# A four-layer fused kernel: the turning of x3 one step later, the routing behind the o gate, and the routing weights turned in the tile that uses them

## The chip, the cores and the metric

The kernel runs on one core of a Trainium2 chip. The core has five engines with a queue of instructions each: TensorE (PE; its weight loads are PEld), VectorE (DVE), ScalarE (ACT), GpSimd (POOL) and SyncE (SP). Each engine works through its own queue in order, and engines wait for one another by semaphores. The metric is the time on the device in microseconds (us); lower is better.

## What is computed

The input x is 2 x 2048 tokens of 128 features, in float32. Four layers follow one another, each added to its input and then normalised over the features:

```python
x = _layernorm(x + linear_attention(x))          # 16 heads, chunks of 128 tokens
x = _layernorm(x + int8_linear(x))               # x quantised by one scale for all of x
x = _layernorm(x + gated_recurrence(x))          # x2 -> x3
x = _layernorm(x + mixture_of_experts(x))        # x3 -> out

# gated recurrence: c = f*c + i*z along the tokens, y = o * tanh(layer_norm(c)*ln_w + ln_b)
# mixture: 8 experts of 176 hidden units, two chosen for each token, and a shared part of 352
router = xf @ Wg
top_logits, idx = jax.lax.top_k(router, K)
w = zeros.at[arange, idx].add(softmax(top_logits))
h = silu(xf @ W1[e]) * (xf @ W2[e]);  y = sum over e of (h @ W3[e]) * w[:, e]
y = y + (silu(xf @ Ws1) * (xf @ Ws2)) @ Ws3
```

## The kernel before, in words

The 4096 tokens are 8 tiles of 512. Attention runs first for all tiles (0 to about 180 us), since the int8 layer needs one scale over everything. Then the other three layers run in a software pipeline. A tile of the mixture is 14 blocks of 128 hidden units (`NJ` = 14): first the `SHARED` = 3 blocks of the shared part, then 11 routed blocks. A block has an up part (`up`: six matmuls of 512 columns into a gate bank `ps_g` and a value bank `ps_u`), a middle part (`block_silu` on ScalarE, `block_product` on VectorE, `block_high` on ScalarE, `block_low` on GpSimd) and a down part (`down`: three matmuls into bank 5). The up part runs three blocks ahead of the down part (`AHEAD` = 3).

`moe_tile(t, ...)` stands in every engine's program and loops over j = 0 to 13. Between the blocks of tile t it places, by step numbers 2j and 2j + 1, the work on later tiles: `recur(t+2, step)` (int8 product, its norm, the four gates, the cell), `quantise(t+3, step)`, and `emit(t+1, step)` (norm of the cell, x3 and routing). The step numbers alone set where something stands in each engine's queue, and nothing is sorted while it runs. The ramp (`ramp`) is the same for tiles 0 and 1, in an order written out by hand.

The steps that matter here, before the change:

- `recur`: gates f, i, z, o on TensorE at steps 15, 17, 19, 21, each followed one step later by its tanh on ScalarE (each gate product also waits for the tanh of the gate before it, since they share bank 6). VectorE makes `iz` at step 20 and the scan `cell` at step 21. TensorE turns the cell at step 24, and VectorE takes its `stats` behind that. GpSimd makes the shift and rstd at step 25, ScalarE `c_norm` at step 0 of the next tile, and the int8 product `bank<-w8T,xqT` (step 2) of the tile after waits for `c_norm`, as it writes the same bank.
- `emit`: x3 is normed on ScalarE at steps 13 and 14. TensorE turns it at step 15 (`bank<-ident,x`), ScalarE and VectorE split it into `x3T_hi` (16) and `x3T_lo` (17), and TensorE makes the router's logits (18.5). `route` on VectorE has three parts (19, 22, 23) around a tanh on ScalarE (`tanh_arg`, 21). TensorE turns the weights `w_units` at 25, and ScalarE copies them to `w_bc` at 26.
- All turned tiles of `emit` pass through bank 7 (`ps_b`), one after the other.
- `block_product` of the first routed block (j = `SHARED`) waits for `w_bc`: `gu` = value bank times `w_bc`, then `hid` = `gu` times the gate bank, in which silu was done in place.
- `finish_norm` on ScalarE (j = 10, 11, from tile 1 on) norms the output rows of the tile before, `x<-y_moe`, in two halves.

## Time and profile before

| | us |
|---|---|
| median of 3 runs | 532.29 (530.65 to 533.07) |
| the profiled execution, its own time | 529.39 |
| span of its profile | 527.4 |
| PE busy | 483.8 (92%) |
| DVE busy | 407.0 (77%) |
| ACT busy | 321.6 (61%) |
| POOL busy | 307.6 (58%) |

The span is the time from the first to the last recorded instruction, and 2.0 us of the execution lie outside it. Matmuls overlap in the pipeline, so PE's busy time is not what it costs to issue them. Line numbers such as L1516 are those of the kernel before.

### The profile page before, as it was taken

Reading aid. Unit: us, or ns where it says so; the run is one execution under the profiler, and the core shown is the slowest. Engines: PE = TensorE matmul, PEld = TensorE weight load, DVE = VectorE, ACT = ScalarE, POOL = GpSimd, SP = SyncE. Lnnn points to the kernel's source line nnn. Section 1 sums busy time; section 2 is a strip of 40 time slices with the busy share of each in tenths; the row PEclk is TensorE's granted clock in tenths of the full one; section 3 lists DMA queues with packets and bytes.
Section 4 is the critical chain, followed back from the end, with each engine's and each line's share of the span. In section 5 each row is a group of like instructions: output and inputs, shape, how many; then the busy total and the mean of one; then the engine's idle time right before and its main releaser. Section 6 shows DMA issues by size and latency. Waiting matters only on the chain. (4 is left out here: it accounts for less than half of the span.)

```text
span 527.4 us, 12278 instructions
## 1 busy us (share of the span) xinstructions
PE 483.8 (92%) x4123; PEld 389.2 (74%) x4123; DVE 407.0 (77%) x1077; ACT 321.6 (61%) x702; POOL 307.6 (58%) x416
## 2 busy tenths in 40 slices
PE   7999999999998779799999899999899999999994
PEld 6888888888887556577777677777677777677783
DVE  3688777777788775696797797797797797888685
ACT  4556666666652264566757666767757757756553
POOL 6846346356355031575676666766667667567553
PEclk9999999999999799999999999999999999999998
DMA  5700000000000000000000000000000000000001
GB/s 137 181 24 21 3 22 22 3 22 3 2 2 3 0 1 1 1 2 0 2 1 1 22 1 1 22 1 1 21 1 2 20 2 1 22 0 1 21 1 40
DMA packets 15075, 8.33 MB, mean 16 GB/s; under 512 B 1603, under 2 KB 15014, under 8 KB 15014
## 3 DMA queue, kind: packets, MB, share of 16 engines
q1 hardware_dynamic: 15014, 7.56, 5.4%
q8 instruction: 33, 0.54, 0.4%
q14 instruction: 28, 0.23, 0.2%
HBM read 5.46 MB, written 2.10 MB: 14 GB/s over the span
## 5 line engine op out<-in xcount | busy, mean ns | idle before, releaser
L1033 POOL TENSOR_TENSOR hid_lo<-hid,hid_hi 128x512 fp32r<-128x512 f32 (+1 forms) x111 | 143.8, 1297 | 96.8 <-ACT hid_hi L727 93.3
L1534 DVE TENSOR_TENSOR gu<-bank0to,w_bc 128x512 f32<-128x512 f32 x88 | 60.6, 689 | 31.4 <-PE bank0to L1660 29.6
L1656 PE MATMUL bank0to<-x3T_hi,w_hi 128*128 128x512 f32 (+1 forms) x192 | 78.5, 409 | 0.0
L1660 PE MATMUL bank0to<-x3T_lo,w_hi 128*128 128x512 f32 (+1 forms) x192 | 75.9, 395 | 0.1
L1657 PE MATMUL bank0to<-x3T_hi,w_lo 128*128 128x512 f32 (+1 forms) x192 | 75.7, 394 | 0.0
L727 ACT ACTIVATE hid_hi<-hid 128x512 fp32r<-128x512 f32 (+1 forms) x112 | 69.9, 624 | 7.3 <-DVE hid L1542 6.0
L1538 DVE TENSOR_TENSOR hid<-gu,bank0to 128x512 f32<-128x512 f32 x64 | 44.0, 688 | 20.4 <-ACT bank0to L716 18.7
L716 ACT ACTIVATE bank0to<-bank0to 128x512 f32<-128x512 f32 x64 | 37.6, 588 | 29.5 <-PE bank0to L1660 29.4
L1141 DVE TENSOR_TENSOR scores<-bank0to,causal_spans 128x1280 f32<-128x1280 f32 x32 | 47.6, 1487 | 9.2 <-PE bank0to L1729 9.1
L1656 PE MATMUL bank<-hid_hi,w_hi 128*128 128x512 f32 (+1 forms) x112 | 44.8, 400 | 0.0
L1660 PE MATMUL bank<-hid_lo,w_hi 128*128 128x512 f32 (+1 forms) x112 | 44.4, 396 | 0.1
L1657 PE MATMUL bank<-hid_hi,w_lo 128*128 128x512 f32 (+1 forms) x112 | 44.3, 395 | 0.0
L1768 PE MATMUL bank<-scores,v_own 128*36 128x128 f32 (+4 forms) x1024 | 43.6, 237 | 0.0
L1768 PEld LDWEIGHTS bank<-scores,v_own 128*36 128x36 f32 (+1 forms) x1024 | 40.0, 115 | 4.1 <-issue 1.0
L1660 PEld LDWEIGHTS bank0to<-x3T_lo,w_hi 128*128 128x128 f32 (+1 forms) x192 | 35.8, 187 | 9.3 <-DVE x3T_lo L1464 0.5
L1657 PEld LDWEIGHTS bank0to<-x3T_hi,w_lo 128*128 128x128 f32 (+1 forms) x192 | 36.0, 187 | 7.4
L1656 PEld LDWEIGHTS bank0to<-x3T_hi,w_hi 128*128 128x128 f32 (+1 forms) x192 | 35.9, 187 | 7.5 <-ACT x3T_hi L695 0.2
L526 ACT ACTIVATE v_own<-v_tok 32x128 f32<-32x128 f32 x120 | 38.0, 317 | 2.9
L1729 PE MATMUL bank0to<-qT,k_heads 32*128 32x128 f32 (+3 forms) x1024 | 35.0, 273 | 2.8 <-POOL k_heads L884 2.8
L1729 PEld LDWEIGHTS bank0to<-qT,k_heads 32*128 32x128 f32 x1024 | 31.5, 186 | 7.8 <-POOL k_heads L884 3.8
L992 POOL TENSOR_TENSOR rstd<-var_eps,minus_half 128x4 f32<-128x4 f32 x27 | 30.0, 1110 | 4.0
L539 ACT ACTIVATE numT<-bank 100x256 f32<-100x256 f32 x32 | 12.3, 384 | 25.9 <-PE bank L1768 25.9
(256 smaller groups left out, 1110.0 us busy)
## 6 DMA issues: line engine op xcount, KB each, us to landing
x_cur<-in_L_attn_x_dram SPq DMA_DIRECT2D x8, 256.0 KB, 2.9
out_dram<-x SPq DMA_DIRECT2D x7, 256.0 KB, 2.3
w_ff<-in_L_ffn_W_dram SPq DMA_DIRECT2D x2, 704.0 KB, 5.7
w_ff<-in_L_ffn_W_dram SPq DMA_DIRECT2D x8, 88.0 KB, 4.2
w_ff<-in_L_ffn_Ws_dram SPq DMA_DIRECT2D x2, 176.0 KB, 6.6
w_nat<-in_L_attn_W_dram SPq DMA_DIRECT2D x1, 256.0 KB, 3.4
out_dram<-x SPq DMA_DIRECT2D x2, 128.0 KB, 1.8
w_raw<-in_L_ffn_weight_int_dram SPq DMA_DIRECT2D x1, 128.0 KB, 3.5
```

Of the source, the lines that this page charges most:

```text
L526: nc.scalar.activation(v_own[p][32 * r:32 * r + 32, :, QUADS * b:QUADS * (b + 1), r, 0:D], v_tok[p][32 * b:32 * b + 32, :, r::4, 0:D], ACT ...
L716: nc.scalar.activation(ps_g[j % 3][:], ps_g[j % 3][:], ACT.Silu).then_inc(s["silu_ready"], 1)
L727: nc.scalar.activation(hid_hi[b][0:m], hid[b][0:m], ACT.Copy).then_inc(s["hi_ready"], 1)
L1033: nc.gpsimd.tensor_tensor(hid_lo[b][0:m], hid[b][0:m], hid_hi[b][0:m].bitcast(F32), ALU.subtract)\
L1141: nc.vector.tensor_tensor(scores[c % 2][:], ps_scores, causal_spans[:].unsqueeze(1).to_broadcast([P, QUADS, SCORES]), ALU.mult).then_inc(s ...
L1534: nc.vector.tensor_tensor(gu[j % 2][:], ps_u[j % 2][:], w_bc[p][:], ALU.mult)\
L1538: nc.vector.tensor_tensor(hid[b][:], gu[j % 2][:], ps_g[j % 3][:], ALU.mult)\
L1656: nc.tensor.matmul(o, w1, x_hi, start=first, stop=False)
L1657: nc.tensor.matmul(o, w0, x_hi, start=False, stop=False)
L1660: return nc.tensor.matmul(o, w1, x_lo, start=False, stop=last)
L1729: ins = nc.tensor.matmul(ps_scores[:, g, at:at + span], k_heads[p][rows, 4 * n + b, :, :].rearrange("p r j -> p (r j)"), qT[p][rows, end - ...
L1768: ins = nc.tensor.matmul(ps_numT[64 * (g % 2):64 * (g % 2) + cols, end - size:end], v_own[p][:, n, :, :, :].rearrange("p q r d -> p (q r d ...
```

## The change

x3 is turned at step 17 in place of 15, behind the i gate; its two halves come at 18 and 19, and the logits at 20.5. `route` part 0 runs at step 21 and parts 1 and 2 together at 23, and `tanh_arg` at 22. The weights are turned at step 28, which is in tile t itself, at j = 0 behind `down(t, 0)`. ScalarE's copy follows `block_high` at j = 0. The first routed block multiplies the value bank by silu first (silu goes to SBUF for it) and by `w_bc` second. In the ramp the steps are renumbered.

```diff
@@ -236,7 +236,7 @@
             return ps_a2 if t == 1 else pb[6]
 
         FILL = {("amax", 7): 3, ("x1 0", 7): 4, ("x1 1", 7): 17, (1, 2): 3, (0, 21): 4, (1, 12): 4, (1, 15): 2, (1, 17): 3, (1, 19): 3,
-                ("out", 15): 4}
+                ("out", 17): 4}
 
         def x1T_bank(t):
             return pb[7] if t < 3 else pb[6]
@@ -294,16 +294,16 @@
             second(17, 18)
             out(10, 11, 13, 14)
             second(19)
-            out(15, 16, 17)
+            out(17, 18, 19)
             up_first()
             second(20, 21, 22)
-            out(18.5, 19)
+            out(20.5, 21)
             begin(0)
-            out(21, 22, 23)
+            out(22, 23)
             begin(1)
             second(24, 25)
             begin(2)
-            out(25, 26)
+            out(28)
 
 
         s = {n: sem(n) for n in (
@@ -688,16 +688,16 @@
                     if not (isinstance(t, int) and t < 2):
                         act.wait_ge(s["ymoe_ready"], t - 1)
                     layer_norm(2, t, step - 13, lambda n: x3[p][:, n, :], lambda n: ps_b[:, P * n:P * n + P])
-                elif step == 16:
+                elif step == 18:
                     act.wait_ge(s["x3T_ps"], t + 1)
                     if not (isinstance(t, int) and t < 2):
                         act.wait_ge(s["u_ps"], NJ * (t - 1))
                     nc.scalar.activation(x3T_hi[p][:], ps_b[:], ACT.Copy).then_inc(s["x3hi_ready"], 1)
-                elif step == 21:
+                elif step == 22:
                     act.wait_ge(s["arg_ready"], t + 1)
                     act.wait_ge(s["route_step"], ROUTE * t)
                     nc.scalar.activation(tanh_arg[:], arg[:], ACT.Tanh, scale=0.5).then_inc(s["targ_ready"], 1)
-                elif step == 26:
+                elif step == 28:
                     act.wait_ge(s["wT_ps"], t + 1)
                     if not (isinstance(t, int) and t < 2):
                         act.wait_ge(s["gu_ready"], NJR * (t - 1))
@@ -708,7 +708,7 @@
                 n = NJ * t + j
                 m = units(j)
                 act.wait_ge(s["g_ps"], n + 1)
-                if j < SHARED:
+                if j <= SHARED:
                     if not (isinstance(n, int) and n < 2):
                         act.wait_ge(s["hid_ready"], n - 1)
                     nc.scalar.activation(silu_g[j % 2][0:m], ps_g[j % 3][0:m], ACT.Silu).then_inc(s["silu_ready"], 1)
@@ -785,6 +785,8 @@
                             block_high(t + 1, 1 - p, ahead - NJ - 1)
                     elif ahead == NJ:
                         block_high(t, p, NJ - 1)
+                    if j == 0 and t:
+                        emit(t, p, 28)
                     if t + 2 < NT:
                         recur(t + 2, p, 2 * j + 1)
                     if not last:
@@ -1456,15 +1458,18 @@
                         norm_var(2, t, LN_EPS)
                 elif step == 13 and norm_at_once(2, t):
                     norm(2, t, lambda n: x3[p][:, n, :], lambda n: ps_b[:, P * n:P * n + P], subs=(0, 1))
-                elif step == 17:
+                elif step == 19:
                     dve.wait_ge(s["x3T_ps"], t + 1)
                     dve.wait_ge(s["x3hi_ready"], t + 1)
                     if not (isinstance(t, int) and t < 2):
                         dve.wait_ge(s["u_ps"], NJ * (t - 1))
                     nc.vector.tensor_tensor(x3T_lo[p][:], ps_b[:], x3T_hi[p][:].bitcast(F32), ALU.subtract)\
                       .then_inc(s["x3lo_ready"], 1)
-                elif step in (19, 22, 23):
-                    route(t, (19, 22, 23).index(step))
+                elif step == 21:
+                    route(t, 0)
+                elif step == 23:
+                    route(t, 1)
+                    route(t, 2)
 
             def route(t, part):
 
@@ -1528,9 +1533,14 @@
                 if n >= 4:
                     dve.wait_ge(s["hi_ready"], n - 3)
                     dve.wait_ge(s["lo_ready"], n - 3)
-                if j >= SHARED:
-                    if j == SHARED:
-                        dve.wait_ge(s["wT_ready"], t + 1)
+                if j == SHARED:
+                    dve.wait_ge(s["silu_ready"], n + 1)
+                    nc.vector.tensor_tensor(gu[j % 2][:], ps_u[j % 2][:], silu_g[j % 2][:], ALU.mult)\
+                      .then_inc(s["gu_ready"], 1)
+                    dve.wait_ge(s["gu_ready"], NJR * t + 1)
+                    dve.wait_ge(s["wT_ready"], t + 1)
+                    nc.vector.tensor_tensor(hid[b][:], gu[j % 2][:], w_bc[p][:], ALU.mult).then_inc(s["hid_ready"], 1)
+                elif j > SHARED:
                     nc.vector.tensor_tensor(gu[j % 2][:], ps_u[j % 2][:], w_bc[p][:], ALU.mult)\
                       .then_inc(s["gu_ready"], 1)
                     dve.wait_ge(s["gu_ready"], NJR * t + j - SHARED + 1)
@@ -1954,12 +1964,12 @@
                     for n in range(SUB):
                         ins = turn(ps_b[:, P * n:P * n + P], y_lstm[:, P * n:P * n + P])
                     ins.then_inc(s["yl_ps"], 1)
-                elif step == 15:
+                elif step == 17:
                     pe.wait_ge(nm_r[2], SUB * (t + 1))
                     for n in range(SUB):
                         ins = turn(ps_b[:, P * n:P * n + P], x3[p][:, n, :])
                     ins.then_inc(s["x3T_ps"], 1)
-                elif step == 18.5:
+                elif step == 20.5:
                     pe.wait_ge(s["x3hi_ready"], t + 1)
                     pe.wait_ge(s["x3lo_ready"], t + 1)
                     pe.wait_ge(s["router_ready"], 1)
@@ -1971,7 +1981,7 @@
                         ins = nc.tensor.matmul(ps_b[:, o:o + EXPERTS], x3T_lo[p][:, tok], w_router_2[:, 0, :],
                                                start=False, stop=True)
                     ins.then_inc(s["logit_ps"], 1)
-                elif step == 25:
+                elif step == 28:
                     pe.wait_ge(s["route_step"], ROUTE * (t + 1))
                     for n in range(SUB):
                         ins = turn(ps_b[:, P * n:P * n + P], w_units[:, n, :, :].rearrange("p e u -> p (e u)"))
@@ -2049,6 +2059,8 @@
                     if not last:
                         emit(t + 1, 1 - p, 2 * j + 0.5)
                     down(t, p, j)
+                    if j == 0 and t:
+                        emit(t, p, 28)
                     if j == 2 and t:
                         finish(t - 1)
                     if t + 2 < NT:
```

The names in the rows below: `cell_0`, `iz` and `carry` belong to the recurrence of tile t + 2, `logits` to `arg` and `in_order` to `w2x` to the routing of tile t + 1, `x<-y_moe` to the output of tile t - 1, and `hid<-silu_g` is a block of the shared part.

VectorE in moe tile 2, steps 20 to 23, before, from `iz`:

```order
L1382 SCALAR_TENSOR_TENSOR iz<-tanh_i,tanh_z 128x512
L1534 TENSOR_TENSOR gu<-bank0to,w_bc 128x512
L1538 TENSOR_TENSOR hid<-gu,bank0to 128x512
L1390 SCALAR_TENSOR_TENSOR cell_0<-f_gate,carry,iz 128x512
L1399 COPY carry<-cell_0 128x1
L1502 TENSOR_TENSOR in_order<-at_least,rev_index 128x32
L1504 SCALAR_TENSOR_TENSOR score_e<-above,in_order 128x32
L1507 MAX sorted_s<-score_e 128x8 x4
L1509 TENSOR_TENSOR chosen<-score_e,sorted_s 128x32
L1542 TENSOR_TENSOR hid<-silu_g,bank0to 128x512
L1513 SCALAR_TENSOR_TENSOR w2x<-tanh_arg,chosen 128x32
L1516 TENSOR_SCALAR w_units<-w2x 128x512
```

and after, from `cell_0`:

```order
L1392 SCALAR_TENSOR_TENSOR cell_0<-f_gate,carry,iz 128x512
L1401 COPY carry<-cell_0 128x1
L1492 TENSOR_REDUCE logits<-bank 128x32
L1496 MAX sorted_l<-logits 128x8 x4
L1498 TENSOR_TENSOR two_largest<-sorted_l 128x4
L1499 TENSOR_TENSOR at_least<-logits,sorted_l 128x32
L1500 TENSOR_TENSOR above<-logits,sorted_l 128x32
L1502 SCALAR_TENSOR_TENSOR arg<-logits,two_largest 128x32
L1552 TENSOR_TENSOR hid<-silu_g,bank0to 128x512
L1507 TENSOR_TENSOR in_order<-at_least,rev_index 128x32
L1509 SCALAR_TENSOR_TENSOR score_e<-above,in_order 128x32
L1512 MAX sorted_s<-score_e 128x8 x4
```

Part 0 of the routing (`logits` to `arg`) stood just ahead of `iz` and now stands behind the scan and ahead of the next tile's first block (`hid<-silu_g`). Part 1 (`in_order` to `chosen`) stood ahead of that block and now follows it, with part 2 (`w2x`, `w_units`) behind; the next row on this engine is the cell's `stats` in both, and it belongs to `cell_0`.

ScalarE in the same tile, from the `hid_hi` of j = 10 to the first blocks of the next tile, before:

```order
L727 ACTIVATE hid_hi<-hid 128x512
L699 ACTIVATE tanh_arg<-arg 128x32
L650 ACTIVATE tanh_o<-bank,gate_bh 128x512
L596 ACTIVATE x<-y_moe,shift,rstd 128x128 x2
L714 ACTIVATE silu_g<-bank0to 128x512
L727 ACTIVATE hid_hi<-hid 128x512
L714 ACTIVATE silu_g<-bank0to 128x512
L727 ACTIVATE hid_hi<-hid 128x512
L704 ACTIVATE w_bc<-bank 128x512
```

and after:

```order
L727 ACTIVATE hid_hi<-hid 128x512
L650 ACTIVATE tanh_o<-bank,gate_bh 128x512
L699 ACTIVATE tanh_arg<-arg 128x32
L596 ACTIVATE x<-y_moe,shift,rstd 128x128 x2
L714 ACTIVATE silu_g<-bank0to 128x512
L727 ACTIVATE hid_hi<-hid 128x512
L714 ACTIVATE silu_g<-bank0to 128x512
L727 ACTIVATE hid_hi<-hid 128x512
```

`tanh_arg` has moved behind `tanh_o`. It still stands ahead of the second half of `x<-y_moe` and of the `silu_g` of the next tile's first block. The copy `w_bc` is gone from this place; it now stands at j = 0 of the next tile, behind `c_norm` and a `silu_g` and `hid_hi`.

## Rows read from the trace of the kernel before

**Rows 1.** Waits of the matmul engine, 222 to 520 us: total us, times, longest.

```profile
PE bank L1652 <- ACT x L596: 5.8, 13, 0.7
PE bank L1652 <- DVE w_units L1516: 3.1, 5, 0.8
```

**Rows 2.** Timeline of TensorE, one tile: start us, us, instruction, [idle before, releaser].

```profile
318.26 0.39 PE L1656 MATMUL bank<-x2T_hi,wT_hi 128*128 128x512 f32 x1
...
319.76 0.66 PE L1652 MATMUL bank<-ident,x 128*128 128x128 f32 x4 [0.64 <-ACT x L596]
...
322.35 0.40 PE L1656 MATMUL bank<-x2T_hi,wT_hi 128*128 128x512 f32 x1
...
324.45 0.17 PE L1969 MATMUL bank<-w_router,x3T_hi 128*128 128x16 f32 x1
...
325.26 0.47 PE L1656 MATMUL bank<-hid_hi,w_hi 128*128 128x512 f32 x1
...
334.91 0.65 PE L1652 MATMUL bank<-ident,w_units 128*128 128x128 f32 x4 [0.15 <-DVE w_units L1516]
...
339.99 0.38 PE L1869 MATMUL bank<-w8T,xqT 128*128 128x128 bf16 x4 [0.24 <-ACT c_norm L596]
```

**Rows 3.** Timeline of ScalarE, the same tile.

```profile
320.62 0.70 ACT L629 ACTIVATE tanh_f<-bank,gate_bh 128x512 f32<-128x512 f32 x1
...
326.93 0.69 ACT L644 ACTIVATE tanh_z<-bank,gate_b 128x512 f32<-128x512 f32 x1 [1.86 <-PE bank L1660]
...
329.72 0.69 ACT L650 ACTIVATE tanh_o<-bank,gate_bh 128x512 f32<-128x512 f32 x1 [0.18 <-PE bank L1660]
330.31 0.87 ACT L596 ACTIVATE x<-y_moe,shift,rstd 128x128 f32<-128x128 f32 x2
331.08 0.58 ACT L714 ACTIVATE silu_g<-bank0to 128x512 f32<-128x512 f32 x1
...
338.33 1.51 ACT L596 ACTIVATE c_norm<-bank,shift,rstd 128x128 f32<-128x128 f32 x4
```

**Rows 4.** Timeline of VectorE, the same tile.

```profile
325.98 0.22 DVE L1487 TENSOR_REDUCE logits<-bank 128x32 f32<-128x64 f32 x1
...
326.98 1.28 DVE L1495 TENSOR_TENSOR above<-logits,sorted_l 128x32 f32<-128x32 f32 x1
...
328.29 0.68 DVE L1382 SCALAR_TENSOR_TENSOR iz<-tanh_i,tanh_z 128x512 f32<-128x512 f32 x1
...
330.21 1.76 DVE L1390 TENSOR_TENSOR_SCAN cell<-f_gate,carry,iz 128x512 f32<-128x512 f32 x1
...
332.08 0.18 DVE L1502 TENSOR_TENSOR in_order<-at_least,rev_index 128x32 f32<-128x32 f32 x1
...
333.61 0.67 DVE L1542 TENSOR_TENSOR hid<-silu_g,bank0to 128x512 f32<-128x512 f32 x1
...
334.77 0.88 DVE L1298 BATCH_NORM_STATS2 stats<-bank 128x6 f32<-128x128 f32 x4
```

**Rows 5.** Timeline of GpSimd, the same tile.

```profile
326.91 1.31 POOL L1033 TENSOR_TENSOR hid_lo<-hid,hid_hi 128x512 fp32r<-128x512 f32 x1
```

**Rows 6.** Timeline of VectorE, the two tiles before it.

```profile
246.90 0.18 DVE L1495 TENSOR_TENSOR above<-logits,sorted_l 128x32 f32<-128x32 f32 x1
...
251.69 0.19 DVE L1504 SCALAR_TENSOR_TENSOR score_e<-above,in_order 128x32 f32<-128x32 f32 x1
...
254.20 0.88 DVE L1298 BATCH_NORM_STATS2 stats<-bank 128x6 f32<-128x128 f32 x4
...
291.78 1.25 DVE L1504 SCALAR_TENSOR_TENSOR score_e<-above,in_order 128x32 f32<-128x32 f32 x1
```

**Rows 7.** Timeline of TensorE, the int8 products of the next layers' tiles, first to last.

```profile
259.41 0.38 PE L1869 MATMUL bank<-w8T,xqT 128*128 128x128 bf16 x4 [0.22 <-ACT c_norm L596]
...
300.06 0.38 PE L1869 MATMUL bank<-w8T,xqT 128*128 128x128 bf16 x4 [0.22 <-ACT c_norm L596]
...
420.53 0.38 PE L1869 MATMUL bank<-w8T,xqT 128*128 128x128 bf16 x4 [0.24 <-ACT c_norm L596]
```

## The prediction

> **What bounds the kernel now.** I read the waits of TensorE first, since it is busy 92% of the span and its gaps are what a reordering can win. In the mixture stage it waits 13 times for a norm on ScalarE (5.8 us in all) and 5 times for `w_units` (3.1 us) [rows 1]. The timeline of one tile says which: the turning of x3 at 319.76 waited 0.64 us for ScalarE's norm, the turning of `w_units` at 334.91 waited 0.15 us, and the int8 product at 339.99 waited 0.24 us for `c_norm` [rows 2]. The last one matters most. It is there in each of the five int8 products from 259.41 to 420.53, with 0.22 to 0.24 us each time [rows 2, 7]. TensorE only just waits there, but every tile does it. Behind it stands a chain: `stats` of the cell on VectorE starts at 334.77 [rows 4], GpSimd makes the shift, ScalarE starts `c_norm` at 338.33 [rows 3], and the product starts at 339.99, so 5.22 us after `stats` began. One tile type earlier it is 254.20 to 259.41, so 5.21 us [rows 6, 7]. So the period of a tile is set by when VectorE reaches `stats`, and TensorE's earlier waits (x3, `w_units`) are partly slack ahead of that: if they vanish and `stats` isn't sooner, TensorE waits longer at the int8 product.
>
> The five products lie 161.12 us apart from first to last, so 40.28 us a tile. The one from 300.06 to 339.99 took 39.93; the other kind, in which `score_e` took 1.25 us [rows 6], is the slower.
>
> **The change, part by part.** I follow moe tile 2 from the f gate at 318.26 [rows 2] and ask when `stats`, at 334.77 before, would start.
>
> *x3 turned at step 17.* The turning before took TensorE from 318.96 (the f gate's three matmuls, 0.7) to 319.76. Without it the next block starts at once, and nine matmuls later comes the i gate. From 319.76 to 322.35 is 2.59 us [rows 2], with about 0.4 for the turning, so 2.2 for the nine: the gate could start at 321.1. But it waits for `tanh_f`, which ends at 321.32 [rows 3] and hangs on ScalarE behind the same x3 norms. So the i gate starts at 321.4, 0.95 earlier. Of the 0.95, 0.4 is the turning, which now follows, so the real gain is 0.55. x3's wait is gone here, since TensorE comes to it 2 us later.
>
> *The logits at step 20.5.* They took TensorE 324.45 to 325.26, 0.8 us [rows 2], ahead of the z gate. Now they come behind it. The z gate is thus 0.55 + 0.8 = 1.35 earlier, and so is `tanh_z`, which ended at 327.62 [rows 3]: now 326.3.
>
> *Routing part 0 behind the scan.* Before, it ran from 325.98 to 328.29 on VectorE, 2.31 us, and held up `iz`, which was due at 327.62 [rows 3, 4]. Now `iz` can start at 326.35. From `iz` to the scan is 1.92, and from the scan to the next row 1.87 [rows 4], so part 0 starts at 330.15. How long does it take? `above` took 1.28 us in this tile and 0.18 in another [rows 4, 6]. At 326.98 GpSimd had just begun a `hid_lo`, 326.91 to 328.22 [rows 5], and `above` ended with it, at 328.26. Without that, part 0 costs 2.31 - 1.10 = 1.21 us. In the new place GpSimd has nothing new to do (see below), so I take 1.21 and `arg` is done at 331.4.
>
> The rule behind those two rows is in the Trainium skill, page "SBUF — State Buffer", section "Who interferes with whom": a VectorE instruction with two SBUF inputs blocks against a GpSimd instruction that reads SBUF, and whoever is second waits for the whole of the first. The trace agrees: 1.28 us beside a `hid_lo`, 0.18 without. The rule speaks against one part of this change: the new second product, `hid` = `gu` times `w_bc`, has both inputs in SBUF, where it had one in PSUM. By the rule that product could be 1.3 us longer once a tile, 7 x 1.3 = 9.1 us more if it lay on the path every time; by the other rows, in which nothing of it lies there, the sum has 0 for it.
>
> *`tanh_arg` behind the o gate.* This is what I expect to cost. ScalarE's `tanh_o` would be done by about 330.2, but `tanh_arg` now waits for `arg` at 331.4, and behind it are queued the second half of the output norm and the silu of the next tile's first block. VectorE waits for that silu in its `hid`, and it stands ahead of parts 1 and 2 and of `stats`. Before, silu started at 331.08 and `hid` only at 333.61 [rows 3, 4], so it had 2 us of slack. Now: `tanh_arg` 331.45, about 0.2; output norm 0.77 (330.31 to 331.08 [rows 3]), so silu at 332.4; 0.58 for it; `hid` at 333.05. VectorE idles from 331.4 to 333.05, 1.65 us.
>
> *Parts 1 and 2 behind that block.* `hid` and part 2 together took 333.61 to 334.77, 1.16 us. Part 1 took 332.08 to 333.61, 1.53 [rows 4]. Its bounds: the free one is about 0.95, one `hid_lo` beside `score_e` adds 1.25 - 0.19 = 1.06 [rows 6], so 2.0, and a second beside `chosen` up to 0.6 more. Now the `hid_hi` that starts a `hid_lo` follows that same silu, 0.5 later and 0.6 long, so the `hid_lo` starts at about 333.7, when part 1 does. I take 2.0. Then `stats` starts at 333.05 + 1.16 + 2.0 = 336.2, 1.45 later than 334.77.
>
> *Weights turned at j = 0.* The same turning, 0.4 us of TensorE, is in the same tile period. Its wait (3.1 us in all) goes. The first routed block's `hid` is later by the down part, the turning and the copy, some 1.5 us. TensorE needs that bank two blocks later, 4 us on, so I price it at nothing. If that cover is gone, it costs what is over. ScalarE's copy and a later `hid_hi` stand ahead of `tanh_c`, whose chain ends in the x3 norms and `tanh_f`; for this I add 0.1 a tile, between 0 and 0.6.
>
> *The ramp* has the same order in new numbers: 0. *The last tiles*: moe tile 6 has no gates and no cell, so the waits for x3 and for the weights are simply won there, about 0.8.
>
> **Sum.** A tile's period becomes 39.93 + 1.45 = 41.4 for both kinds, against 40.28 now: +1.1. Tile 0 has no output norm (0.77 less), but its `stats` also came sooner before (no long `above`), so I count it the same. Six tiles have a cell: 6 x 1.1 = 6.6, plus 6 x 0.1, less 0.8: +6.4. Against its own execution, 529.39 becomes 535.8. The median of the runs shown is 2.9 above that execution, so I predict 538.7.
>
> The bounds: with part 1 at 0.95, `stats` is 0.4 later, the period 40.3, the sum about -0.5: 531.8. With 0.6 more for `chosen` and 0.6 for the late `tanh_c`, it is 2.3 a tile, 13.8 less 0.8: 545.3.
>
> **Rivals.** *Faster.* ScalarE's wait for `arg` decides it. If the silu is done when VectorE comes to its `hid` (`arg` then would have to be ready by about 329.9, as `tanh_o` starts), `stats` comes at 331.4 + 1.16 + 0.95 = 333.5, 1.3 sooner than before. Then TensorE is the bound, and it wins its waits: x3 seven times 0.64, less 0.3 for `tanh_f` six times, and `w_units` 3.1, so 4.5 - 1.8 + 3.1 = 5.8: 526.5. For it: VectorE has 2.31 us less ahead of the scan. Against: the order of the two engines' queues.
>
> *Same.* The change takes nothing from the chain that ends in the int8 product: what x3 and the weights give back is waited for at `c_norm`, and VectorE's idle time is covered by the saved blocking. That is the lower bound above, 531.8.
>
> *Something else slower:* the new product blocks beside a `hid_lo`, and TensorE waits for its bank (`u_ps` two blocks on). It decides once the product is over 2.5 us late, and would show as a wait of TensorE at a block; it gives up to 1.3 a tile, 7.8 us: 540. I hold it inside the slower case.
>
> **Chances and range.** Slower by `stats` (the forecast) 0.66, same 0.16, faster 0.18. A measurement of this kernel can tell about 0.5%, 2.7 us, from no change. The likeliest case's own range is 534 to 545. To hold 8 in 10 it goes down to the same case, so 530.5 to 545. Slower by over 0.5%: 0.64, since a little of the slower case lies within; same 0.18; faster 0.18.
>
> **What would show it.** Right: the wait of TensorE for x3 is gone and that for `w_units` too, and the wait for `c_norm` at the int8 product is 1 us or more; VectorE idles 1.5 us ahead of the first shared block's `hid`, released by ScalarE; ScalarE idles ahead of `tanh_arg`; `stats` to product is still 5.2; int8 products 41.4 apart. Wrong: products 40 or less apart, no idle time at `tanh_arg`, or a new wait of TensorE in front of an up block.

## The result and the profile after

| | before | after |
|---|---|---|
| median of the runs on one chip | 531.47 (529.36 to 533.07) | 551.61 (550.46 to 554.88) |
| the profiled execution | 529.39 | 551.29 |
| span | 527.4 | 549.4 |
| period of a steady tile (from the int8 products) | 40.28 | 43.48 |

After takes 1.0400 times as long as before, 95% interval 1.0364 to 1.0436. It is 20 us slower, where 6.4 were predicted. The page after, the lines of busy time:

```profile
span 549.4 us, 12286 instructions
PE 490.1 (89%) x4123; PEld 393.8 (72%) x4123; DVE 419.3 (76%) x1077; ACT 320.4 (58%) x702; POOL 305.0 (56%) x416
```

Every engine is busy for a smaller share of a longer span. The waits of TensorE, 222 to 545 us, show where it stands (total us, times, longest):

```profile
PE bank0to L1666 <- DVE hid L1552: 16.2, 7, 2.9
...
PE bank L1666 <- DVE hid L1552: 3.1, 6, 0.6
...
PE bank L1662 <- DVE y_moe L1568: 2.6, 4, 1.1
...
PE bank L1879 <- ACT c_norm L596: 1.1, 2, 0.5
...
PE bank L1662 <- ACT x L596: 0.8, 2, 0.6
```

Nearly all of the 5.8 us for x and the 3.1 for `w_units` [rows 1] are gone. In their place is one wait for `hid` of a shared block in each tile, 2.5 us in each of the four steady tiles. TensorE at that place, in the same tile as [rows 2]:

```profile
347.27 0.50 PE L1666 MATMUL bank0to<-x3T_hi,w_hi 128*128 128x512 f32 x1 [2.52 <-DVE hid L1552]
...
349.86 1.05 PE L1662 MATMUL bank<-ident,w_units 128*128 128x128 f32 x4
350.71 0.63 PE L1879 MATMUL bank<-w8T,xqT 128*128 128x128 bf16 x4
```

The first row is the value product of block 3 of moe tile 3. It needs the value bank that the tile's second block frees when its `hid` is made. The int8 product at 350.71, which waited 0.24 before [rows 2], no longer waits; TensorE has lost its time ahead of it. The row below, of another tile, still has the old wait, 0.54 now.

```profile
437.73 0.38 PE L1879 MATMUL bank<-w8T,xqT 128*128 128x128 bf16 x4 [0.54 <-ACT c_norm L596]
```

VectorE in that tile, against [rows 4]:

```profile
333.78 1.27 DVE L1384 SCALAR_TENSOR_TENSOR iz<-tanh_i,tanh_z 128x512 f32<-128x512 f32 x1 [0.16 <-issue]
...
336.29 1.74 DVE L1392 TENSOR_TENSOR_SCAN cell<-f_gate,carry,iz 128x512 f32<-128x512 f32 x1
...
338.17 0.23 DVE L1492 TENSOR_REDUCE logits<-bank 128x32 f32<-128x64 f32 x1
...
339.02 0.18 DVE L1500 TENSOR_TENSOR above<-logits,sorted_l 128x32 f32<-128x32 f32 x1
339.12 0.18 DVE L1502 SCALAR_TENSOR_TENSOR arg<-logits,two_largest 128x32 f32<-128x32 f32 x1
340.95 0.69 DVE L1552 TENSOR_TENSOR hid<-silu_g,bank0to 128x512 f32<-128x512 f32 x1 [1.65 <-ACT silu_g L714]
341.56 1.29 DVE L1507 TENSOR_TENSOR in_order<-at_least,rev_index 128x32 f32<-128x32 f32 x1
342.89 1.22 DVE L1509 SCALAR_TENSOR_TENSOR score_e<-above,in_order 128x32 f32<-128x32 f32 x1
...
345.41 0.88 DVE L1300 BATCH_NORM_STATS2 stats<-bank 128x6 f32<-128x128 f32 x4
...
346.53 1.28 DVE L1552 TENSOR_TENSOR hid<-silu_g,bank0to 128x512 f32<-128x512 f32 x2
```

ScalarE, against [rows 3], and GpSimd, against [rows 5]:

```profile
339.34 0.23 ACT L699 ACTIVATE tanh_arg<-arg 128x32 f32<-128x32 f32 x1 [1.96 <-DVE arg L1502]
339.47 0.87 ACT L596 ACTIVATE x<-y_moe,shift,rstd 128x128 f32<-128x128 f32 x2
340.25 0.57 ACT L714 ACTIVATE silu_g<-bank0to 128x512 f32<-128x512 f32 x1
340.72 0.62 ACT L727 ACTIVATE hid_hi<-hid 128x512 fp32r<-128x512 f32 x1
341.25 0.58 ACT L714 ACTIVATE silu_g<-bank0to 128x512 f32<-128x512 f32 x1
341.72 0.62 ACT L727 ACTIVATE hid_hi<-hid 128x512 fp32r<-128x512 f32 x1
```

```profile
333.20 1.30 POOL L1035 TENSOR_TENSOR hid_lo<-hid,hid_hi 128x512 fp32r<-128x512 f32 x1
...
341.51 2.54 POOL L1035 TENSOR_TENSOR hid_lo<-hid,hid_hi 128x512 fp32r<-128x512 f32 x2 [4.56 <-ACT hid_hi L727]
```

The rows read in order of cause. `tanh_arg` waits 1.96 us for `arg` at the head of ScalarE's queue. Behind it stand the output norm, the first shared block's silu, which VectorE needs for `hid`, and the `hid_hi` of this tile's last block (340.72), whose `hid` was done at 336.37. VectorE idles 1.65 us. The first shared block's `hid_hi` follows its `hid` at 341.72. So, behind that `hid`, two `hid_lo` run back to back on GpSimd from 341.51 to 344.05, and two small rows of VectorE take 1.29 and 1.22, where such rows took 0.18 and 0.19 [rows 4, 6]. Then come `stats` and, behind it in the same queue, the second block's `hid` for which TensorE waits. So one queue holds both the chain of `c_norm` and TensorE's bank.

### The profile page after: what moved, and what is told of

It reads as the page before. It is cut to its first block and busy times, and to the rows that moved or that the text cites. A ratio compares the mean times of both kernels' runs of the same rounds, so it can differ in the third digit from the quotient of the medians.

```text
span 549.4 us, 12286 instructions
## 1 busy us (share of the span) xinstructions
PE 490.1 (89%) x4123; PEld 393.8 (72%) x4123; DVE 419.3 (76%) x1077; ACT 320.4 (58%) x702; POOL 305.0 (56%) x416
## 5 line engine op out<-in xcount | busy, mean ns | idle before, releaser
L1666 PE MATMUL bank0to<-x3T_hi,w_hi 128*128 128x512 f32 (+1 forms) x192 | 81.5, 424 | 16.2 <-DVE hid L1552 16.2
L1670 PE MATMUL bank0to<-x3T_lo,w_hi 128*128 128x512 f32 (+1 forms) x192 | 77.0, 401 | 0.1
L1544 DVE TENSOR_TENSOR gu<-bank0to,w_bc 128x512 f32<-128x512 f32 x80 | 55.0, 687 | 19.0 <-PE bank0to L1670 17.2
L716 ACT ACTIVATE bank0to<-bank0to 128x512 f32<-128x512 f32 x56 | 32.9, 587 | 28.2 <-PE bank0to L1670 27.8
L1666 PE MATMUL bank<-hid_hi,w_hi 128*128 128x512 f32 (+1 forms) x112 | 46.4, 414 | 0.9 <-ACT yT L732 0.9
L1548 DVE TENSOR_TENSOR hid<-gu,bank0to 128x512 f32<-128x512 f32 x56 | 38.5, 687 | 10.9 <-ACT bank0to L716 9.3
L994 POOL TENSOR_TENSOR rstd<-var_eps,minus_half 128x4 f32<-128x4 f32 x27 | 28.3, 1048 | 4.0
```

The costliest lines, as they stand in the source:

```text
L716: nc.scalar.activation(ps_g[j % 3][:], ps_g[j % 3][:], ACT.Silu).then_inc(s["silu_ready"], 1)
L1544: nc.vector.tensor_tensor(gu[j % 2][:], ps_u[j % 2][:], w_bc[p][:], ALU.mult)\
L1548: nc.vector.tensor_tensor(hid[b][:], gu[j % 2][:], ps_g[j % 3][:], ALU.mult)\
L1666: nc.tensor.matmul(o, w1, x_hi, start=first, stop=False)
L1670: return nc.tensor.matmul(o, w1, x_lo, start=False, stop=last)
```

## The experiments

All ratios are to the kernel before, run beside them on the same chip (its medians there were 530.9, 531.7 and 531.5). The edits are shown by their main lines, against after, and e5's against before. "F to `stats`" is from the start of the f gate to the start of the cell's `stats`.

| kernel | median us | ratio, 95% | period |
|---|---|---|---|
| e1 | 534.13 | 1.0058, 1.0032 to 1.0084 | 41.06 |
| e2 | 541.91 | 1.0217, 1.0188 to 1.0246 | 42.14 |
| e3 | 551.24 | 1.0379, 1.0353 to 1.0405 | 43.53 |
| e4 | 551.25 | 1.0386, 1.0366 to 1.0405 | 43.30 |
| e5 | 529.53 | 0.9982, 0.9950 to 1.0014 | 40.21 |
| e6 | 522.47 | 0.9859, 0.9797 to 0.9921 | 39.18 |
| e7 | 529.69 | 0.9962, 0.9925 to 1.0000 | 40.34 |
| e8 | 533.76 | 1.0055, 1.0022 to 1.0089 | 41.08 |
| e9 | 532.27 | 1.0023, 1.0001 to 1.0044 | 40.77 |
| e10 | 524.84 | 0.9886, 0.9863 to 0.9910 | 39.64 |

**e1, `tanh_arg` one step later.** After, with `tanh_arg` on ScalarE behind the silu instead of ahead of it (and so behind the second half of the output norm and the last block's `hid_hi` as well):

```diff
-                elif step == 22:
+                elif step == 23:
                     act.wait_ge(s["arg_ready"], t + 1)
```

> The changed kernel, with tanh_arg on ScalarE one step later (23): behind the second half of the output norm, the silu of the next tile's first block and the hid_hi of the last one. Nothing else moves. Theory A (VectorE reaches hid of the next tile's first two blocks too late, because the silu stands behind tanh_arg and parts 1 and 2 of the routing stand behind that): VectorE's idle time of 1.65 us ahead of the first shared block goes, the wait of TensorE of 2.5 us for the hid falls to about 1, and the time falls by 10 to 16 us from 551.6, to 536 to 542. Theory B (the new product of the first routed block, with its wait for w_bc and its two SBUF inputs, is the cost): no change, 549 to 553. Theory C (x3 and the logits come too late): no change.

Measured 534.13: 17.5 of the 20.1 us come back from this one row, more than the 10 to 16 expected. ScalarE, then VectorE, of e1 in the same tile:

```profile
332.88 0.58 ACT L714 ACTIVATE silu_g<-bank0to 128x512 f32<-128x512 f32 x1
333.36 0.62 ACT L727 ACTIVATE hid_hi<-hid 128x512 fp32r<-128x512 f32 x1
334.18 0.23 ACT L699 ACTIVATE tanh_arg<-arg 128x32 f32<-128x32 f32 x1 [0.20 <-DVE arg L1502]
```

```profile
334.08 0.69 DVE L1552 TENSOR_TENSOR hid<-silu_g,bank0to 128x512 f32<-128x512 f32 x1
334.68 0.82 DVE L1507 TENSOR_TENSOR in_order<-at_least,rev_index 128x32 f32<-128x32 f32 x1
335.54 0.19 DVE L1509 SCALAR_TENSOR_TENSOR score_e<-above,in_order 128x32 f32<-128x32 f32 x1
...
336.17 1.20 DVE L1514 TENSOR_TENSOR chosen<-score_e,sorted_s 128x32 f32<-128x32 f32 x1
...
338.05 0.88 DVE L1300 BATCH_NORM_STATS2 stats<-bank 128x6 f32<-128x128 f32 x4
```

`hid` has no idle time ahead of it, and from the scan to `stats` it is 6.93 us, where after has 8.7 to 9.2. The two `hid_lo` are now 1.9 us apart (334.15 and 336.03), and each still blocks a row: the end of the first meets `in_order` (0.82), the second meets `chosen` (1.20). So part 1 takes 2.80 us (334.68 to 337.48), where after has 3.28. TensorE's wait for the shared `hid` falls from 16.2 to 5.5 us in the same stretch. The wait at the head of ScalarE's queue is thus the cause of most of the loss.

**e2, part 1 into the idle time.** After, with part 1 ahead of the first shared block and part 2 behind it:

```diff
-                elif step == 23:
-                    route(t, 1)
-                    route(t, 2)
+                elif step in (22, 23):
+                    route(t, step - 21)
```

> The changed kernel, with part 1 of the routing on VectorE one step earlier (22), ahead of the next tile's first shared block, where VectorE idles 1.65 us; part 2 stays at 23, tanh_arg stays in front of the silu. Theory A: part 1 (about 1 us unblocked) fits the idle time, in_order and score_e no longer meet the two hid_lo of GpSimd (they took 1.29 and 1.22 us), stats starts about 3 us sooner after the scan (6 in place of 9.1), the wait of TensorE for the hid vanishes, and the time is 530 to 537. Theory B: 549 to 553. Theory C: 549 to 553.

Measured 541.91: 9.7 us come back, less than the 530 to 537 expected. VectorE of e2:

```profile
337.10 0.18 DVE L1506 TENSOR_TENSOR in_order<-at_least,rev_index 128x32 f32<-128x32 f32 x1
337.32 0.19 DVE L1508 SCALAR_TENSOR_TENSOR score_e<-above,in_order 128x32 f32<-128x32 f32 x1
...
338.83 0.69 DVE L1551 TENSOR_TENSOR hid<-silu_g,bank0to 128x512 f32<-128x512 f32 x1 [0.69 <-ACT silu_g L714]
339.44 1.29 DVE L1517 SCALAR_TENSOR_TENSOR w2x<-tanh_arg,chosen 128x32 f32<-128x32 f32 x1
340.76 1.45 DVE L1520 TENSOR_SCALAR w_units<-w2x 128x512 f32<-128x512 f32 x1
```

Part 1 costs its free price in VectorE's idle time. The two blocked rows didn't vanish: the pair of `hid_lo` (339.39, 2.54 us for both) now meets `w2x` and `w_units`, 1.29 and 1.45. Whatever stands directly behind the first shared `hid` is blocked, twice.

**e3, the old product.** After, with `gu` by `w_bc` first and silu in place, as before (ScalarE's line for the silu, not shown, goes back too):

```diff
-                if j == SHARED:
-                    dve.wait_ge(s["silu_ready"], n + 1)
-                    nc.vector.tensor_tensor(gu[j % 2][:], ps_u[j % 2][:], silu_g[j % 2][:], ALU.mult)\
...
-                elif j > SHARED:
+                if j >= SHARED:
+                    if j == SHARED:
+                        dve.wait_ge(s["wT_ready"], t + 1)
```

> The changed kernel, with the first routed block's product as before: silu in place in the gate bank, gu = value bank times w_bc, hid = gu times gate bank. The weights are still turned at j = 0. Theory A: the product is off the path, so within 2 us of the changed kernel, 549 to 554. Theory B: its second product took 1.42 us beside a hid_lo in place of 0.69, and 7 tiles times that and its wait of 0.3 come back: 541 to 546.

Measured 551.24, no change that can be told. The new product alone isn't the cause.

**e4, TensorE kept busy.** After, with ten matmuls without use in front of the value product of block 3. They start once the tile's `arg` is made, and nothing reads what they write.

```diff
+                if j == 3 and 0 < t < NT - 1:
+                    pe.wait_ge(s["arg_ready"], t + 1)
+                    for _ in range(10):
+                        nc.tensor.matmul(ps_b[:], wT_hi[:, 0, :], w_hi[:, 0:TILE], start=True, stop=True)
                 if not early:
                     pe.wait_ge(s["hid_ready"], n - 1)
```

> The changed kernel, with ten matmuls of 512 columns that nobody reads put on TensorE in front of the wait for hid of the next tile's second block (between the gate and the value product of the block at j = 0), in tiles 1 to 6, so that it is busy for 2.3 us of the 2.5 it waited. In the changed kernel the granted clock is 0.50 for about 3.3 us behind each of those waits. Theory D (the low clock is a cost of its own, which the prediction lacked): the clock stays at 1.00, the stretch from there to the next f gate is 0.6 to 1.6 us shorter, and the time falls by 4 to 9 us, to 542 to 548. Rival: TensorE isn't the bound behind the wait either, the low clock costs nothing, 550 to 553; or the filler itself is in the way, over 553.

This asks whether the clock matters. After the 2.52 us of idle time in after, the granted clock drops. Stretches of 1 us of after; the columns are the busy time of the five engines and then the granted clock:

```profile
347.00:348.00 1.00, 0.73 (x3) 0.48 (x3) 0.81 (x2) 0.75 (x2) 0.85 (x2) 1.00 0.00 0
348.00:349.00 1.00, 0.82 (x3) 0.50 (x2) 0.00 (x0) 0.66 (x2) 0.86 (x3) 0.55 0.00 0
349.00:350.00 1.00, 1.00 (x4) 0.69 (x3) 0.00 (x0) 1.00 (x4) 1.00 (x2) 0.50 0.02 8
350.00:351.00 1.00, 1.00 (x8) 0.94 (x7) 0.16 (x1) 1.00 (x3) 1.00 (x1) 0.50 0.00 0
```

0.50 is 1.2 GHz of the 2.4. In e4 the granted clock stays at 1.00 at this place, and over the run it is 0.988 where after has 0.975. The time is still 551.25. TensorE of e4 one tile earlier, then the counterpart in after:

```profile
303.12 0.50 PE L1666 MATMUL bank0to<-x3T_hi,w_hi 128*128 128x512 f32 x1 [0.19 <-DVE hid L1552]
...
306.21 0.38 PE L1879 MATMUL bank<-w8T,xqT 128*128 128x128 bf16 x4 [0.54 <-ACT c_norm L596]
```

```profile
304.02 0.79 PE L1666 MATMUL bank0to<-x3T_hi,w_hi 128*128 128x512 f32 x1 [2.52 <-DVE hid L1552]
...
307.38 0.39 PE L1879 MATMUL bank<-w8T,xqT 128*128 128x128 bf16 x4
```

From the value product to the int8 product it is 3.09 us in e4 and 3.36 in after. At full clock TensorE comes to the int8 product sooner, and waits there for `c_norm`, 0.53 or 0.54 us in each of five tiles; after has such a wait in two of the five. The chain from `stats` is almost as late as the slowed TensorE, so the low clock is worth 0.27 us here and 0.18 a tile in the mean (43.48 less 43.30), which the times don't tell from nothing. The filler only takes the place of the 2.52 us of idle time, and no part of that time came back.

**e5, the weights alone.** Before, with the weights turned at step 28 and the new product, and nothing else moved:

```diff
-                elif step == 25:
+                elif step == 28:
                     pe.wait_ge(s["route_step"], ROUTE * (t + 1))
...
+                    if j == 0 and t:
+                        emit(t, p, 28)
```

> The kernel before, with one part of the change alone: the routing weights are turned at j = 0 of their own tile and the first routed block has the new product; x3, the logits, the three parts of the routing and tanh_arg stay where they were. Theory A (the routing's new places are the cost, this part only a little): the chain to the cell's stats is as before, 16.5 to 17.2 us from the f gate, and the wait for w_units is gone (3.1 us in five tiles), but the first routed block comes later and with it y_moe and the turning of x_all, which adds 0.7 us from the int8 product to the next f gate: 530 to 536. Theory B (the weights' late turning is the larger cost): over 540.

Measured 529.53, the same within the measurement. The period is 40.21, but its parts moved: from the int8 product to the next f gate it is 18.86, where before has 18.19, and F to `stats` is 0.75 shorter in the mean (16.12 in place of 16.87; `iz` takes 0.68 in both). So the late weights lengthen one part of the tile by 0.67, and the next part gives it back; why was not taken apart. TensorE waits for the output rows `y_moe` 4.5 us in 4 waits, 1.1 at the longest.

**e8 and e9, where the 0.67 us come from.** e8 is e1 with the weights turned and copied at step 27, at the end of the tile before. e9 is e8 with the old product as well.

```diff
-                elif step == 28:
+                elif step == 27:
                     pe.wait_ge(s["route_step"], ROUTE * (t + 1))
...
-                    if j == 0 and t:
-                        emit(t, p, 28)
```

> The changed kernel with tanh_arg at step 23 (534.1 us), and the weights turned and copied one step earlier, at 27, in the tile before, so that w_bc is there when the first routed block comes. Theory E (the late w_bc and the product behind it are what lengthens the stretch from the int8 product to the next f gate from 18.2 to 18.9, over y_moe): 0.3 to 0.9 us less a tile, 529 to 532.5. Rival: what is late there is the silu behind c_norm, not w_bc: 533 to 535.

> The changed kernel with tanh_arg at 23 and the weights turned at 27 (533.8 us), and on top of that the first routed block's product as before: its first part needs only the value bank and w_bc, so it need not wait for the silu behind c_norm. Turned at 27 alone, and the old product alone, left the stretch from the int8 product to the next f gate at 18.86 us. Theory F (whichever of the two is late, w_bc or the silu, the serial pair of products behind it makes y_moe 0.9 us later; only both together take it back): the stretch is 18.2 again, the wait of TensorE for y_moe 0.2 in place of 1.1, and the time 529 to 531. Rival: the hid_lo of GpSimd or something else in the tile's start is what is late, 533 to 535 and the stretch unchanged.

e8 gives 533.76, as e1, and 18.86 again from the int8 product to the f gate. e9 gives 18.19, the value of before, and its waits for `y_moe` are 0.9 us in 4. The place and the product together make the 0.67; to undo either one alone gives nothing (e3, with a mean of 18.82 where after has 18.78, and e8). But e9 is only 1.5 us faster than e8 and above its expected range, since its F to the scan is 11.2 in place of 10.3. Two things make this 0.9: `iz` starts 0.4 later behind the f gate, and it takes 1.80 us where e8 has 1.25 to 1.27, both beside a `hid_lo`. TensorE waits for `tanh_f` 1.3 us in 6 waits, where e8 has 0.2 in one.

**e6, the routing behind `stats`.** e1 with parts 1 and 2 at step 25, behind the cell's `stats`. This is open only because the weights are turned as late as step 28.

```diff
                 elif step == 21:
                     route(t, 0)
-                elif step == 23:
+                elif step == 25:
                     route(t, 1)
                     route(t, 2)
```

> The changed kernel, with tanh_arg at step 23 and with parts 1 and 2 of the routing at step 25, behind the cell's stats and the next tile's second block. With the weights turned at 28 they are not needed sooner. Theory A: the scan comes 10.3 us behind the f gate, stats about 3.7 behind the scan (part 0 1.2, hid 0.6), so 14 in place of 19.5; the int8 product no longer waits for c_norm, the hid of the second block is in time, and TensorE is the bound at a period of 39 to 40: 523 to 530, faster than both kernels. Rival: the two parts now delay the third block's hid or the hid_lo, and TensorE waits there: 531 to 540.

Measured 522.47, 1.4% faster than before, and the fastest of the study. VectorE of e6:

```profile
327.01 1.75 DVE L1393 TENSOR_TENSOR_SCAN cell<-f_gate,carry,iz 128x512 f32<-128x512 f32 x1
...
329.98 0.69 DVE L1553 TENSOR_TENSOR hid<-silu_g,bank0to 128x512 f32<-128x512 f32 x1
330.58 0.88 DVE L1301 BATCH_NORM_STATS2 stats<-bank 128x6 f32<-128x128 f32 x4
...
332.31 0.97 DVE L1508 TENSOR_TENSOR in_order<-at_least,rev_index 128x32 f32<-128x32 f32 x1
```

From the scan to `stats` it is 3.6 us, where before has 4.6 to 5.3. TensorE's wait for the shared `hid` is gone from the list. What is left are 4.6 us for `y_moe`, 3.3 for the turned rows of the recurrence, and 2.0 for `c_norm`. From `stats` to the int8 product it is 6.4 us there, where before has 5.2, so `stats` alone no longer sets when `c_norm` comes.

**e7, part 0 later too.** e6 with part 0 at step 23, behind the first shared block, and `tanh_arg` at 24:

```diff
-                elif step == 21:
+                elif step == 23:
                     route(t, 0)
```

> The changed kernel, with all the routing later: part 0 at 23 (behind the next tile's first block), tanh_arg at 24, parts 1 and 2 at 25. Theory A: hid of the first block 1.2 us sooner than with part 0 at 21, stats in the same place, so the time within 2 us of the run with parts 1 and 2 behind stats, 523 to 531. Rival: tanh_arg at 24 waits for part 0 and stands in front of the second block's silu, the same fault one block on: 2 to 10 us slower than that run.

Measured 529.69, 7.2 us slower than e6. `tanh_arg` again waits ahead of a silu, one block later. VectorE waits for silu at its `hid` 4.3 us in 7 waits, and TensorE for `c_norm` 6.6 in 5. It is the fault of the change once more, at a smaller cost.

**e10, x3 where it was.** e6 with x3, the logits, part 0 and `tanh_arg` at their steps of before:

```diff
-                elif step == 21:
+                elif step == 19:
                     route(t, 0)
-                elif step == 23:
+                elif step == 25:
                     route(t, 1)
                     route(t, 2)
```

> The fastest version (522.5 us: parts 1 and 2 behind the cell's stats, weights at 28) with x3, the logits, part 0 and tanh_arg back in their places of the kernel before. What is left against the kernel before is parts 1 and 2 at 25 and the weights in their own tile. Theory A with the chain as measured: scan 11.0 us behind the f gate in place of 10.3, but part 0 no longer between scan and stats (1.2), so stats is as early or earlier, and TensorE is the bound; x3's wait of 0.6 to 0.7 a tile is back, so 3 to 6 us more than that version, 525 to 529. Rival: x3's move is what carries the gain, and without it the time is that of the kernel before, 530 to 533.

Measured 524.84. e6 is 2.4 us lower, and its period 0.46 us shorter; the two intervals overlap (0.9797 to 0.9921, and 0.9863 to 0.9910), so x3's move is worth little here, if anything. Nearly all of e6's gain is in parts 1 and 2.

## Why the prediction was wrong in its size

The direction and the place of the first idle time were right. The sum was +6.4 and the difference of the two profiled executions is +21.9, of spans +22.0. The spans split as follows, from the int8 products (before 259.41 and 420.53 [rows 7], after 263.80 and 437.73): the ramp +0.4, tile 0 +4.0, four steady tiles 12.8 (3.2 each), and all behind the last product +4.8.

**x3 and the z gate: held. "GpSimd has nothing new to do": failed.** `iz` was due 8.09 us behind the f gate and came 7.81 behind it in the tile shown. But it took 1.27 us, 333.78 to 335.05, beside the `hid_lo` that runs from 333.20 to 334.50. Before, `iz` took 0.68 or 0.69 in every tile, and it was `above` that met this `hid_lo`, the one behind `f_gate` on GpSimd [rows 4, 5]. The prediction counted that row's 1.10 as won; the `hid_lo` now blocks `iz`, 1.27, 1.27, 1.70 and 1.82 us in the four steady tiles. So the scan, due 10.02 behind the f gate, came 10.32 behind it in the tile shown (325.97 to 336.29), and 10.8 and 11.2 in the two tiles behind. e5, where part 0 is still ahead of `iz`, has 0.68 again; e1 and e8, where it is behind, have 1.25 to 1.27.

**Part 0: held.** Part 0 took 1.13 (338.17 to 339.30) against 1.21 predicted, and `above` 0.18.

**`tanh_arg` behind the o gate: held.** VectorE was to idle 1.65 us and did, 1.65. ScalarE was idle 1.96 ahead of `tanh_arg`.

**"Parts 1 and 2 behind that block": the mis-sized term.** The prediction took 2.0 for part 1, with one blocked row, and a second "up to 0.6 more" as its bound. It took 3.28 (341.56 to 344.84). The prediction had the first `hid_lo`, that of the tile's last block, in the right place. It did not have the second, that of the first shared block: its `hid` stood behind part 1 before and now stands ahead of it, so its `hid_lo` falls into part 1. This is why before, where part 1 had only the last block's `hid_lo` beside it, shows one blocked row (rows 4 and 6), and e1 shows two. In after the two `hid_hi` lie only 1 us apart on ScalarE besides, since the last block's, queued behind `tanh_arg`, starts 4.35 us after its `hid` was done; the two `hid_lo` then run without a gap, and part 1 takes 0.5 more than in e1. Two rows of 1.29 and 1.22 are 2.51 us in place of 0.37. In the tile shown `stats` was due 17.94 behind the f gate and came at 19.44: 0.2 us of this arose ahead of `hid`, 1.3 behind it. In the mean of four tiles the 1.6 too many are 0.6 ahead of the scan, all of it in `iz`, and 1.3 in part 1, less 0.3 in the rows between.

The Trainium skill, page "SBUF — State Buffer", section "Who interferes with whom", says that the instruction that issues first holds the shared ports until it ends. By that rule each of two GpSimd rows in a row can block a row of its own, and the trace agrees: `in_order` and `score_e` each end 0.05 us behind their `hid_lo` (342.85 and 344.10 against 342.81 and 344.05). The prediction counted the rule once in part 1, and not for `iz`, whose two inputs are also in SBUF.

**"A period becomes 41.4", and 0.1 for the weights: too low by 2.0.** The terms of a steady tile, mean of four: F to `stats` 16.87 became 19.60, +2.73 where +1.1 was predicted; `stats` to the int8 product 5.22 became 5.11; the product to the next f gate 18.19 became 18.78, +0.6 where the prediction had 0.1.

**"Weights turned at j = 0 ... nothing": too low by 0.5 in its stretch, and right in time as far as the runs tell.** Its cover was said to be TensorE's need of the bank two blocks later. No wait of TensorE shows there, but it wasn't the path. In tile 3 of after, VectorE does this:

```profile
350.84 0.69 DVE L1538 TENSOR_TENSOR gu<-bank0to,silu_g 128x512 f32<-128x512 f32 x1 [3.03 <-ACT silu_g L714]
351.79 1.42 DVE L1542 TENSOR_TENSOR hid<-gu,w_bc 128x512 f32<-128x512 f32 x1 [0.27 <-ACT w_bc L704]
```

The second product takes 1.42 us, where the `hid` of after's other blocks takes 0.69; the rival allowed up to 1.3 more, and it is 0.7. What was behind it is `y_moe`, which TensorE needs to turn the rows of the next int8 layer:

```profile
272.55 0.63 PE L1662 MATMUL bank<-ident,x_all 128*128 128x128 f32 x4 [1.13 <-DVE y_moe L1568]
```

e5, e8 and e9 show its size, 0.67 a tile, and that it needs both parts. They also show that little of it is time: e5, which has all of it, is no slower than before, and e9, which has none, is 1.5 us faster than e8.

**The wait's place: missed.** The prediction looked for 1 us or more at `c_norm`. TensorE waited at the value product of block 3 instead, for the `hid` of a shared block, 2.5 us, at a place 3.4 us ahead of it (347.27 and 350.71), which was its sign for "wrong". It did trace `stats`, but not the row behind `stats` in the same queue, the second block's `hid`. e4 shows that the chain of `c_norm` is late too, by the same `stats`: with the idle time filled, the int8 product waits 0.54 for it in every tile, right behind.

**Tile 0 and the last tiles: missed.** "I count it the same" gave 1.2 for tile 0, measured 4.0. "The waits are simply won" and one tile with a cell gave about +0.4 for what is behind the last product, measured +4.8. Part of it are the waits below: 2.90 at the start of moe tile 6, behind the last cell, and 0.61 and 1.42 at the blocks of moe tile 7, where the prediction saw only waits that go away:

```profile
478.01 0.80 PE L1666 MATMUL bank0to<-x3T_hi,w_hi 128*128 128x512 f32 x1 [2.90 <-DVE hid L1552]
...
510.96 0.47 PE L1666 MATMUL bank<-x3T_hi,w_hi 128*96 128x512 f32 x1 [0.61 <-DVE hid L1552]
...
515.41 0.50 PE L1666 MATMUL bank0to<-x3T_hi,w_hi 128*128 128x512 f32 x1 [1.42 <-DVE hid L1552]
```

Together: four tiles by 2.0 are 8, tile 0 2.8, the end 4.4 and the ramp 0.4, so the 15.6 that the sum missed, by stretches of the trace. How the 4.0 and the 4.8 split into single waits was not taken apart by an experiment.

**The rivals.** The faster one asked whether silu is done when VectorE comes to its `hid`. In e1 and e6 it is. The time of 526.5 then needs `stats` to be early as well: e1, with parts 1 and 2 still ahead of it, is 534.13, and e6, without them, is 522.47. The slower one, the new product, is not the cause: e3 takes it out, and nothing changes. A wait of TensorE at a block, its sign, came from the shared block's `hid` instead.

## What to carry to other kernels

Ahead of moving a short row that waits, list what is queued behind it on its engine and when each of those is due: here 0.23 us of `tanh_arg`, one step too early, cost 17.5 us. List it for the late rows' neighbours too; a row behind `stats` held TensorE, not only `stats`. And a price read from a trace in one order (one `hid_lo`, one blocked row) holds for that order. When rows move, ask which rows the GpSimd work will stand beside in the new one: here it was a second `hid_lo` in part 1, and `iz` in place of `above`. A queue that is held up makes it worse, since the work that it feeds then comes out in a bunch.

## What the runs showed of the hardware that wasn't expected

- Two `hid_lo` back to back block two VectorE rows in turn, 1.29 and 1.22 us for rows of 0.18 and 0.19. A long row is blocked as well: `iz`, 128x512, took 1.27 to 1.82 in place of 0.68. It isn't limited to rows that read two tensors: in e2 `w2x` took 1.29, and `w_units`, which reads `w2x` alone, 1.45 in place of 0.43.
- TensorE's granted clock fell to 0.50 around an idle time of 2.52 us, and not at a fixed place: it was 0.50 as work resumed at 304.02, fell 1 us behind the resumption at 347.27 (in the stretch 348 to 349), and 2 us behind that at 390.62 (392 to 393); behind the 2.55 us that end at 434.63 the stretch 436 to 437 is still at 1.00. Matmuls came every 0.43 us at the low clock, from 304.62 to 306.75, and 0.23 apart at the full one.
- That low clock had next to no price (551.25 without it, 551.61 with it), since the chain of `c_norm` lets the int8 product go only 0.27 us sooner than TensorE came there at the low clock.
